# A mask multiply on VectorE moved behind the token mixing and the tanh gate in a fused attention and feed-forward kernel

## What was changed

The mask multiply of pD into `Am_sb`, with its waits and its entry in pD's gate, moves within `emit_P` from before the gate product to behind the wrt products and their tanh. In VectorE's own list it now follows the mixing operations, the last of which copies `xtail`, and stands ahead of the cast of `t_l` into `l_hi`. In the first step the casts of wf, wo, wrt, wkt and wvt come ahead of it as well. The lists of the other engines are as before.

```diff
@@ emit_P
             pre["a_done"] = val("T")
-            em("vector", lambda e: e.tensor_tensor(out=Am_sb[:], in0=pD[:, 0:512],
-                                                   in1=mask4[:], op=ALU.mult),
-               waits=[("T", pre["a_done"]), CONSTS, ("V", val("V"))], inc="V")
-            reader(pD, "V")
-            pre["am_done"] = val("V")
 
             wg = need_weight("wf")
...
                        in_=b[:, 0:512], func=AF.Tanh, scale=0.5),
                        waits=[("T", tdone)], inc="S")
                     reader(bank, "S")
+
+            em("vector", lambda e: e.tensor_tensor(out=Am_sb[:], in0=pD[:, 0:512],
+                                                   in1=mask4[:], op=ALU.mult),
+               waits=[("T", pre["a_done"]), CONSTS, ("V", val("V"))], inc="V")
+            reader(pD, "V")
+            pre["am_done"] = val("V")
 
             if use_preload:
```

## The program it belongs to

```python
xn = _layernorm(x, axis=-1)
# attention
q = _swish((xn @ Wq).reshape(b, t, H, K)); k = _swish((xn @ Wk).reshape(b, t, H, K))
v = (xn @ Wv).reshape(b, t, H, V)
f = jax.nn.log_sigmoid((xn @ Wf).reshape(b, t, H, M)) / GATE_LOGIT_NORMALIZER
s = 1.0 - jnp.exp(f)
o = _gsa_recurrence(q, k, v, s, f, scale=K ** (-0.5))
o = o * jax.lax.rsqrt(jnp.mean(o * o, axis=-1, keepdims=True) + NORM_EPS) * g_norm_w
attn = o.reshape(b, t, H * V) @ Wo
# feed-forward with the token before
xr = mu_r * xn + (1.0 - mu_r) * x_prev      # x_prev: xn shifted by one token
xk = mu_k * xn + (1.0 - mu_k) * x_prev
r = jax.nn.sigmoid(xr @ W_r)
ffn = r * (jnp.square(jax.nn.relu(xk @ W_k)) @ W_v)
out = x + attn + ffn
```

## Where the time went without the edit

| | |
|---|---|
| time, median of 2 runs | 2054.44 us (2053.76 to 2055.13) |
| the profiled execution's own time | 2052.86 us |
| its span (slowest core, core 1; all cores 2047.1 to 2051.3) | 2051.3 us |
| TensorE matmuls, busy | 1314.3 us, 64% of the span |
| VectorE, busy | 813.8 us, 40% |
| ScalarE, busy | 512.6 us, 25% |
| mean granted TensorE clock, core 1 | 0.757 of full speed |
| DMA over the span | 65.76 MB, mean 32 GB/s |

### One profiled run, no edit

How to read it: one execution, slowest core, us unless ns; L and a number is a source line. 1 busy time by engine, 2 the same in 40 slices (tenths; PEclk the granted TensorE clock), 3 DMA queues, 4 the chain that set the end, 5 groups by cost and what they waited for, 6 DMA issues and landing times.

```text
span 2051.3 us, 22926 instructions; the slowest of 8 cores (2047.1 to 2051.3 us)
## 1 busy us (share of the span) xinstructions
PE 1314.3 (64%) x8172; PEld 783.9 (38%) x8172; DVE 813.8 (40%) x1857; ACT 512.6 (25%) x1105; POOL 43.4 (2%) x80
## 2 busy tenths in 40 slices
PE   2406675866767586666757676675767667576764
PEld 1203432534444253433425343342444334243432
DVE  2234344253434425343352534435243443524243
ACT  1002222222222222322222232322223232222321
POOL 0000000000000000000000000000000000000000
PEclk9757695968779586876958687695878869677785
DMA  6770000000000000000000000000000000000000
GB/s 179 218 224 21 21 21 11 11 21 21 21 21 21 11 11 21 21 21 21 1 31 11 21 21 21 21 1 31 11 21 21 21 21 1 31 11 21 21 1 21
DMA packets 19135, 65.76 MB, mean 32 GB/s; under 512 B 2256, under 2 KB 3664, under 8 KB 19024
## 3 DMA queue, kind: packets, MB, share of 16 engines
q0 software_dynamic: 12736, 47.19, 6.7%
q1 hardware_dynamic: 6288, 17.12, 2.8%
HBM read 47.52 MB, written 16.78 MB: 31 GB/s over the span
## 4 chain that ended last, share of the span: by engine, by line
PE 49%; DVE 28%; ACT 9%; issue 7%; DMA 5%; DVEq 1%; SPq 0%; ACTq 0%; POOL 0%; POOLq 0%
PE pB L167 17%; PE pA L167 16%; PE pC L167 6%; DVE fstage L468 5%; PE pF L167 4%; DVE hv L826 3%; PE pD L167 2%; PE pT L172 2%; PE pE L167 2%; DVE lnscr L296 2%; ACT xn_bf L884 2%; DVE xn_bf L335 1%; DVE hv_bf L831 1%; DVE fstage L582 1%; DVE tmp L577 1%
## 5 line engine op out<-in xcount | busy, mean ns | idle before, releaser
L167 PE MATMUL pA<-wrt_sb,fstage 128*128 128x512 bf16 x256 | 85.9, 497 | 200.1 <-DVE xtail L473 200.1
L435 DVE TENSOR_TENSOR Am_sb<-pD,mask_sb 128x512 bf16<-128x512 f32 x16 | 11.1, 692 | 327.8 <-PE pD L167 327.8
L167 PE MATMUL pC<-wo_sb,xn_bf 128*128 128x512 bf16 x256 | 111.2, 613 | 28.6 <-ACT xn_bf L884 28.6
L167 PEld LDWEIGHTS pA<-wrt_sb,fstage 128*128 128x128 bf16 x256 | 28.9, 118 | 245.9 <-issue 230.8
L659 ACT ACTIVATE t_l<-t_e,t_linv 128x256 f32<-128x256 f32 x32 | 16.3, 510 | 373.9 <-DVE t_linv L642 373.9
L491 ACT ACTIVATE stage<-pA 128x512 f32<-128x512 f32 x32 | 19.1, 598 | 302.0 <-PE pA L167 302.0
L172 PE MATMUL pT<-identb_sb,xn_bf 128*128 128x128 bf16 x256 | 32.4, 306 | 92.1 <-DVE xnT L359 66.6
L506 DVE CAST l_hi<-t_l 128x512 bf16<-128x512 f32 x16 | 6.8, 427 | 202.6 <-ACT t_l L502 202.6
L167 PE MATMUL pD<-v_sb,spp 128*64 128x256 bf16 x64 | 19.6, 409 | 96.8 <-ACT o_bf L798 96.8
L172 PE MATMUL pT<-identb_sb,k_sb 128*128 128x128 bf16 x256 | 31.5, 261 | 75.6 <-ACT kT_sb L673 75.6
L167 PE MATMUL pA<-wvt_sb,xnT 128*128 128x512 bf16 x256 | 60.4, 378 | 24.9 <-DVE xnT L533 16.8
(11 more groups left out here) (162 smaller groups left out, 2688.0 us busy)
## 6 DMA issues: line engine op xcount, KB each, us to landing
out<-ob POOLq DMA_DIRECT2D x32, 512.0 KB, 2.9
xb<-x POOLq DMA_DIRECT2D x30, 512.0 KB, 4.8
stage<-wq POOLq DMA_DIRECT2D x2, 1024.0 KB, 8.6
fstage<-wq SPq DMA_DIRECT2D x2, 1024.0 KB, 8.6
fstage<-wk SPq DMA_DIRECT2D x2, 1024.0 KB, 6.3
stage<-wk POOLq DMA_DIRECT2D x2, 1024.0 KB, 6.2
fstage<-wv SPq DMA_DIRECT2D x2, 1024.0 KB, 7.0
stage<-wv POOLq DMA_DIRECT2D x2, 1024.0 KB, 6.3
```

What stands on the lines that cost most here:

```text
L167: e.matmul(out=o, lhsT=l, rhs=r, start=st, stop=sp),
```

## On the chip

The edit saved 7.8% of the run time.

The changed kernel takes 1894.5 us (median; the kernel before took 2055.8 us in the same comparison), a ratio of 0.9222 with a 95% interval of 0.9192 to 0.9251. The forecast was 1893 us. The profiled execution took 1892.0 us; its slowest core has a span of 1890.5 us. (Some executions had the cores of a die at a lower clock; the ratios leave these out.)

What follows compares the result with a forecast made beforehand. The prediction took VectorE's program order as the bound, the mask multiply's wait holding up the mix. 15 steps of 10.3 us (8.59 idle, 1.7 clock) give 154 us, the first step 7: 2054 - 154 - 7 = 1893 us, range 1866 to 1922.

Steps and rivals of the forecast that it cites:

- The idle term: TensorE before the first wrt product: its 8.59 us wait for the mixed input goes entirely, in each of 15 steps.
- The clock term: First eight wrt matmuls: with no idle stretch the clock stays up, 3.42 us becoming 1.73 us, 1.7 us more a step.
- The first step: VectorE's casts stood 10.36 us behind the same multiply; without that the loads go on earlier, an estimated 7 us.
- The sum: Whole kernel: 2054 - 154 (15 steps of 10.3 us) - 7 (first step) = 1893 us.
- The strongest objection: wrt to wvt: clock falls in 45 us of unbroken TensorE work, about 20 us a step, near 2200 us; slower: 0.02.

## Looking back

### Why the prediction was right

**The main cause.** VectorE executes its list in order. In the kernel before, a mask multiply that had to wait for a late TensorE product stood ahead of the token mixing, which itself needed nothing late. So the mixing ran after the q, k and v projections instead of beside them, and TensorE stood idle before the first of the feed-forward products (wrt) for 8.59 to 8.76 us in each of the 15 steps after the first until the mixed input was there. With the multiply behind the mixing this idle time is gone in all 15 steps, and the time fell from 2055.8 us to 1894.5 us. That the wait is the cause and not the operation was shown from both sides. With the multiply at its old place and only its product issued 5.2 us earlier, the idle time fell by the same 5.2 us, to 3.42 us, and the kernel took 1961.3 us. With a second multiply of 0.69 us at the old place that waits for nothing, the changed kernel kept its time (1897.6 us; the ratios to the kernel before, 0.920 and 0.9222, lie within each other's intervals; 0.69 us more in each step would have given 0.927). Everything behind the wait counts by its duration: with half of the mixing ahead of the multiply 3.01 us of idle time were left and the profiled execution took 1947.7 us.

The Trainium skill says the same of the queue (TensorE: Matmul & The Clock Gate, section "Architectural detail: the array is 16× 32×32, not 1× 128×128"): VectorE's queue is strictly first in, first out. The trace agrees: in 21.17 us VectorE began none of the operations behind the multiply, though their input was there: TensorE read the same tile (xnT) for the q products from 1085.40 us on, 22 us before the multiply.

**The idle term: that TensorE's 8.59 us before the first wrt product would go entirely, in each step: right.** 15 x 8.6 = 129 us. None of it came back as another wait: the work behind the first wrt product moved ahead whole. The stretch from the end of the first step's mixing to the end of the kernel shows it: from the kernel before to the kernel after it shrank by 154.9 us on core 0 (from 2047.8 - 154.6 = 1893.2 us to 1890.5 - 152.2 = 1738.3 us), and by 154.3 to 159.9 us on the eight cores, 156.1 us on average. The forecast for these 15 steps, idle time and clock together, was 154 us.

**The clock term: that the first eight wrt matmuls would run at full clock and save 1.7 us a step: the mechanism right, the size right in part by luck.** Before, the granted clock was 0.54 over the first eight wrt matmuls after the idle stretch, close to the lower of its two levels (1.2 of 2.4 GHz), and 1.00 behind them. After the change it is 1.00 throughout. That the idle time is the reason was shown by filling it in the kernel before with 38 matmuls of no use: with all waits of VectorE as they were, the first eight were at full clock in all 15 steps and the kernel took 25 us less by its ratio of 0.9878 (17 to 32 us by the interval). The forecast's 1.7 us was 3.42 us for the first eight matmuls of one step less 1.73 us for the next eight, but the first time is counted from the start of a stream and the second from the end of one group to the end of the next. Counted like the 3.42 us, eight matmuls at full clock take 1.89 us, so these eight lost 1.5 us to the clock; the other 0.16 us was gained too, but belongs to the idle time: in the unbroken stream the first wrt product starts 0.16 us before the last gate product has ended, so that the break of 8.59 us cost 8.75 us. Left out was that the second eight were slow in part too, in four of the 15 steps. Both together made 26.3 us of clock loss, 1.76 us a step.

The Trainium skill describes this gate (the same page, section "What's actually happening"): the clock has two levels and is set by how busy TensorE has been of late. The trace agrees, with 1.00 during work and about half behind the idle stretch.

**The first step, forecast as 7 us: a little too much.** In the first step VectorE stood about 10 us before the same multiply, with the casts of the loaded weights behind it; the 7 us was an estimate with no working. The mixing of the first step ended 1.6 to 8.9 us sooner on the eight cores, 5.4 us on average (2.4 us on core 0). Part of this spread is not the change's: the last cast ahead of it, of wv, came 2.7 us later on core 0 and 4.7 us sooner on core 2 than in the kernel before. Counted from that cast, the mixing came forward by 2.5 to 6.7 us, 4.8 us on average. Not all of the wait was lost time before, because two loads were under way in it. On core 0 the cast of wf came forward from 79.58 to 74.92 us, but the next cast only from 80.71 to 80.10 us, and it now waits 3.96 us for its load.

**The sum.** On core 1, from which the idle and clock figures of the kernel before are taken, 129.2 us of idle time, 15 x 0.16 = 2.4 us and 26.3 us of clock make 157.9 us for the 15 steps; measured there are 157.5 us. On the mean of the cores 156.1 + 5.4 = 161.5 us, against 161.3 us between the medians.

**The strongest objection, that TensorE would not hold full clock while it works for 45 us without a break: not so here.** The granted clock was 1.00 from the first q product to the end of the wkt stage and the first wvt products, 44 us, and over the first 30 us of it, in which the core's TensorE was 98% busy, it was 1.00 on all eight cores. In the 13.5 us behind them TensorE was 83% busy, so a stretch of 45 us wholly without a break did not come about and is not tested.

### What to carry to other kernels

When an engine's costliest idle time is before an operation whose result is needed late, look at what stands behind it in the same list: work that is ready and that another engine waits for should go first. The price to expect is the idle time of the engine that waits for that work, not that of the engine that holds it up (8.6 us a step here, not 21.2 us), plus the slow matmuls behind the idle stretch if the granted clock shows a fall. The wait may be moved as well as the operation, and either helps by as much of the idle time as it takes away, until the work is ready before it is asked for; beyond that, as the extra multiply showed, more slack is worth nothing.

### What the runs showed of the hardware

How often the clock fell after an idle stretch went with its length in these kernels (one length to a kernel, so that what else differs between them is not ruled out), but not from one step to the next in a fixed way. Of the 15 steps after the first, in the profiled core of each kernel, the first eight wrt matmuls were slow in all 15 after 8.6 us of idle time, in 8 after 3.42 us (and in part in a ninth, after 3.58 us), in 5 after 3.01 us, and in none after 0.39 to 0.56 us. In the idle stretch itself the granted clock can still read as full: 0.95 over the 3.3 us before the slow matmuls at 1067.7 us, and 1.00 over the 2.9 us before those at 1063.7 us (windows of the two kernels; the second line of each is that of the matmuls).

The kernel with the earlier product:

```profile
1064.30:1067.60 3.30, 0.00 (x0) 0.00 (x0) 3.06 (x9) 0.00 (x0) 0.00 (x0) 0.95 0.00 0
1067.70:1070.90 3.20, 3.18 (x9) 1.13 (x10) 0.00 (x0) 0.00 (x0) 0.00 (x0) 0.53 0.00 0
```

The kernel with half of the mix ahead of the multiply:

```profile
1060.70:1063.60 2.90, 0.00 (x0) 0.00 (x0) 2.62 (x8) 0.00 (x0) 0.00 (x0) 1.00 0.00 0
1063.70:1067.10 3.40, 3.40 (x9) 1.17 (x10) 0.00 (x0) 0.00 (x0) 0.00 (x0) 0.50 0.00 0
```

So the cost of an idle stretch is read from the clock of the matmuls behind it, not from the clock within it.
